# TensorE accumulates a unit before it packs the third and fourth part of the next tile

## The diff under test

In a unit that packs a tile, TensorE's work on parts 2 and 3 (counted from 0) moves from ahead of the piece's transposes and the accumulation to behind the accumulation, ahead of the piece's sum. Nothing else changes.

```diff
                 if k in PIECE_AT:
                     begin_piece(k)
-                if scan:
-                    pack_part(SCAN_AT[k] + 1, 2)
-                    pack_part(SCAN_AT[k] + 1, 3)
                 piece = k in PIECE_AT and PIECE_AT[k][1] is not None
                 if piece:
                     turn_piece(k)
                 pe.wait_ge(weighted, k + 1)
                 for s in range(SIZES[k]):
                     last = nc.tensor.matmul(acc[:, c * D:(c + 1) * D], ident[:], kv[:, START[k] + s, D:2 * D],
                                             start=(s == 0), stop=(s == SIZES[k] - 1))
                 last.then_inc(summed, 1)
+                if scan:
+                    pack_part(SCAN_AT[k] + 1, 2)
+                    pack_part(SCAN_AT[k] + 1, 3)
                 if piece:
                     sum_piece(k)
```

## The computation

```python
q = (x @ Wq + bq).reshape(n, H, C)
k = (x @ Wk + bk).reshape(n, H, C)
v = (x @ Wv + bv).reshape(n, H, C)
attn = einsum('nhc,mhc->hnm', q, k) / sqrt(C)
neg = where(adj == 0.0, -inf, attn)
e = where(adj == 0.0, 0.0, exp(neg - max(neg)))
alpha = e / sum(e)
out = einsum('hnm,mhc->hnc', alpha, v)
x_r = x @ Ws + bs
beta = sigmoid(concat([out, x_r, out - x_r]) @ Wb)
return layernorm(x + beta * x_r + (1 - beta) * out)
```

## Baseline

| | before |
|---|---|
| time, median of 3 runs | 2195.66 us (2176.19 to 2198.16) |
| the profiled execution | 2184.46 us, span 2182.6 us |
| TensorE matmul busy | 1142.0 us (52%) |
| VectorE busy | 1313.5 us (60%) |
| ScalarE busy | 834.6 us (38%) |
| GpSimd busy | 1202.7 us (55%) |
| granted TensorE clock, mean | 0.676 |

### Profiler output for the unedited kernel

One profiled execution on the slowest core, in us unless ns is written; L12 is line 12 of the kernel. 1 busy time (PEld: TensorE's weight loads), 2 busy tenths in 40 slices (PEclk: granted clock), 3 DMA queues, 4 the chain that ended last, 5 costly groups with the idle time before them and its releaser, 6 DMA issues.

```text
span 2182.6 us, 19935 instructions
## 1 busy us (share of the span) xinstructions
PE 1142.0 (52%) x4648; PEld 693.8 (32%) x4708; DVE 1313.5 (60%) x3330; ACT 834.6 (38%) x1581; POOL 1202.7 (55%) x1745
## 2 busy tenths in 40 slices
PE   6215444576456745457556434764485563342444
PEld 5103223344224423234234222433152241231233
DVE  5668666586556775356656553646384766754355
ACT  2324232244534453334635343553464563230112
POOL 4535636656466646674664566456626554656362
PEclk9557667576767666667667767766586786565565
DMA  9729636476657656565676646675577575213130
GB/s 346 294 84 307 228 136 219 147 258 216 240 181 270 239 197 219 179 239 214 226 269 219 246 147 246 228 259 176 210 269 261 182 290 186 82 60 94 53 88 28
DMA packets 129220, 438.45 MB, mean 201 GB/s; under 512 B 25319, under 2 KB 60606, under 8 KB 96334
## 3 DMA queue, kind: packets, MB, share of 16 engines
q1 hardware_dynamic: 74718, 297.15, 37.1%
q0 software_dynamic: 53808, 135.83, 20.1%
q10 hardware_dynamic: 576, 4.19, 0.5%
HBM read 417.69 MB, written 19.44 MB: 200 GB/s over the span
## 4 chain that ended last, share of the span: by engine, by line
DVE 25%; issue 24%; PE 21%; another core or an unknown queue 10%; DVEq 9%; ACT 8%; ACTq 1%; POOL 0%; DMA 0%; POOLq 0%
PE s_ps_w L764 6%; PE s_acc L911 5%; DVE s_raw L1126 4%; DVE s_kv L1124 3%; ACT s_mask L935 3%; DVE s_wtop L1164 3%; DVEq L1163 3%; ACT s_diag L952 3%; DVE s_kv L1146 2%; PE s_ps_key L809 2%; PE s_ps_key L827 2%; DVE s_top L1208 1%; DVEq L1313 1%; DVE s_d_max L1324 1%
## 5 line engine op out<-in xcount | busy, mean ns | idle before, releaser
L734 POOL DMA_INDIRECT s_kv<-kv_rows,s_rec_in x1057 | 1053.4, 997 | 719.8 <-issue 335.0
L764 PE MATMUL s_ps_w<-s_mask,s_bit_w 128*128 128x512 bf16 x1001 | 369.4, 519 | 286.1 <-ACT s_mask L935 192.2
L935 ACT ACTIVATE s_mask<-s_adj_in 128x2048 bf16<-128x2048 f32 x252 | 478.1, 1899 | 71.0 <-remote 31.7
L911 PE MATMUL s_acc<-s_kv,ident 128*128 128x128 f32 x2114 | 331.5, 319 | 259.6 <-issue 192.4
L911 PEld LDWEIGHTS s_acc<-s_kv,ident 128*128 128x128 f32 x2114 | 315.7, 234 | 277.7 <-issue 196.8
L764 PEld LDWEIGHTS s_ps_w<-s_mask,s_bit_w 128*128 128x128 bf16 x1008 | 114.5, 122 | 498.2 <-ACT s_mask L935 238.8
L959 ACT COPY s_xs<-s_ps_x 128x128 f32<-128x128 f32 x63 | 16.4, 260 | 407.6 <-PE s_ps_x L786 209.1
L827 PE MATMUL s_ps_key<-s_d_v,s_d_wT 128*128 128x32 f32 x512 | 87.1, 308 | 152.1 <-issue 143.4
L715 POOL DMA_INDIRECT out_rows<-s_yout,s_rec_in x63 | 64.7, 1026 | 174.6 <-ACT s_yout L988 160.8
L1124 DVE TENSOR_TENSOR s_kv<-s_kv,s_ps_q 128x1792 f32<-128x1792 f32 (+17 forms) x76 | 152.7, 2009 | 9.9 <-issue 8.4
L1126 DVE TENSOR_REDUCE s_raw<-s_kv 128x56 f32<-128x1792 f32 (+17 forms) x76 | 152.6, 2007 | 10.1 <-issue 4.8
(11 more groups left out here) (258 smaller groups left out, 1525.3 us busy)
## 6 DMA issues: line engine op xcount, KB each, us to landing
s_adj_in<-in_adj SPq DMA_DIRECT2D x248, 1024.0 KB
s_kv<-kv_rows,s_rec_in POOLq DMA_INDIRECT x1057
kv_rows<-s_kv SPq DMA_DIRECT2D x16, 512.0 KB, 7.6
s_rec_in<-node_records SPq DMA_DIRECT2D x62, 106.0 KB
s_kv<-in_x_cols SPq DMA_DIRECT2D x4, 1024.0 KB, 8.4
s_adj_in<-in_adj ACTq DMA_DIRECT2D x4, 1024.0 KB
s_d_in<-in_x_cols SPq DMA_DIRECT2D x8, 512.0 KB
s_d_v<-kv_rows SPq DMA_DIRECT2D x8, 512.0 KB
```

The source lines that it names most:

```text
L734: nc.gpsimd.indirect_dma_start(out=kv[0:n, START[k] + s], out_offset=None, in_=kv_dram[:, :], in_offset=bass.IndirectOffsetOnAxis(ap=rec_i ...
L764: last = nc.tensor.matmul(w[:], bit_w[:, slab], mask[:, k % 2, s * WORD:(s + 1) * WORD], start=False, stop=(slab == SLABS - 1))
L911: last = nc.tensor.matmul(acc[:, c * D:(c + 1) * D], ident[:], kv[:, START[k] + s, D:2 * D], start=(s == 0), stop=(s == SIZES[k] - 1))
L935: nc.scalar.activation(mask[:, q % 2], adj_in[:, q % ADJ_RING], ACT.Sign, accum_out=edges[:, t, h:h + 1]).then_inc(masked, 1)
```

## A guess before measuring

The prediction took GpSimd's gathers, with 20 stops for accumulations (238.9 us), and the other engines' loop as shared limits. A 2.7 us delay at each stop gave 54 us at most; about half, 25 us, made 2220 us, range 2170 to 2270 us.

## On the chip

Slower: a run takes 2.0% more time than it did.

The changed kernel took 2230.86 us (median of 10 runs, 2223.12 to 2236.11), the kernel before, run beside it, 2186.16 us (10 runs, 2175.33 to 2198.16). The ratio is 1.0203, with a 95% interval of 1.0173 to 1.0232: 44 us slower. The profiled execution took 2223.04 us, with a span of 2221.2 us against 2182.6 us before.

A forecast was written before the change was run, and what follows sets the result against it.

The forecast's parts named there:

- a slowdown of over 1%: Outcome for the whole kernel: slower by over 1%, chance 0.46, against 0.34 within 1% and 0.20 faster by over 1%.
- the packing lay in idle time: TensorE before the accumulation: packing parts three and four fills time otherwise idle, so moving it brings the accumulation forward by nothing.
- the unit that the prediction read: One unit's timeline: packing from 1187.27 for 1.89 us, weighting ends at 1190.72, accumulation runs 1191.15 to 1194.22.
- ScalarE's next masks would be held: ScalarE, two mask buffers: the next mask needs part three packed, now at about 1195.2, so it starts 2.9 us later.
- the exponential of the next unit would move by 2.7 us: ScalarE after two masks of 3.9 us: the exponential moves from 1196.77 to about 1199.5, 2.7 us later.
- a tight unit: A unit where the 2.7 us delay counts; it vanishes where GpSimd is ahead or VectorE sorts.
- 25 us would be lost: Whole kernel: about half of at most 54 us taken as lost, 25 us, which makes 2220 us.
- 20 stops: Places where GpSimd stops gathering for an accumulation, 238.9 us in all; only there can a delay reach the end.
- the 54 us: Claimed most that could be lost: one tight unit, 2.7 us, for each of GpSimd's 20 stops.
- an accumulation ahead of a late mask might free slots sooner: TensorE where an adjacency load is late: accumulating at once frees value slots sooner and lets gathers go on; 2155 us.
- The rival: Strongest way to the other side: earlier accumulation at late adjacency loads, ending at 2155 us; faster by over 1%, chance 0.20.
- The 40 us: Part given back of ScalarE's 71.0 us idle before its masks, 31.7 us of it put down to loads; ends at 2155 us.

## Review

### Why the prediction was right, and where it fell short

The prediction was slower, 2220 us, in a range of 2170 to 2270 us; the kernel took 2230.86 us, 44 us more than the 2186.16 us measured beside it (ratio 1.0203, 1.0173 to 1.0232).

The main cause of the outcome is that TensorE's packing of parts 2 and 3 moved out of time in which TensorE waited for the weighted values anyway, and into the stretch right behind the accumulation, in which ScalarE waits for TensorE. The start of the accumulation gained next to nothing by it: from the end of a weighting to the first matmul of its accumulation it was 55.2 us before and 46.5 us after, summed over all 76, and TensorE's wait for weighted values rose from 67.0 us to 146.7 us. At the same time GpSimd, which gathers for the units ahead, stopped 287.2 us instead of 238.9 us for accumulations. The loss has three parts: masks held up, 0.8 to 1.0% (18 to 21 us); the dense piece's sum and the spread of keys held up, 0.68% (15 us); and 0.53% (12 us) whose cause is open. The shares are differences between successive kernels, so they add up by construction. By the intervals of the ratios the first two are uncertain by some 0.4 to 0.5% to either side and the last by 0.25% (an estimate).

The time fell well inside the range, and the way was right, but the range was 100 us wide and a slowdown of over 1% had a chance of 0.46. The size was not right.

- **That the packing lay in idle time, so that the accumulation would gain nothing.** Right. In the unit that the prediction read, the accumulation started 0.43 us behind the weighting before and 1.25 us behind it after. It came later because the piece's transposes ahead of it took 1.97 us in place of 1.10 us.
- **That ScalarE's next masks would be held, having two buffers.** Right, and shown twice. ScalarE's idle time before its masks went from 71.0 us to 482.4 us; four mask buffers cut it to 18.9 us and took the loss from 2.03% to 1.21%, where four buffers in the kernel before changed nothing (ratio 1.0008). A wait that held the masks in the kernel before, with TensorE's order untouched, cost 0.96% (0.60 to 1.32) by itself; it held them for somewhat less, 378.4 us of idle time.
- **That the exponential of the next unit would move by 2.7 us in a tight unit.** It moved by 3.7 us in the unit that was read: from 6.1 us to 9.8 us behind the end of the weighting. The accumulation starts later and takes 3.53 us for 26 matmuls instead of 3.07 us.
- **That 25 us would be lost, half of 2.7 us at each of 20 stops.** This is the term that was mis-sized: the whole measured 44 us. For the held masks, the only thing it priced, 25 us is near the 18 to 21 us measured, but that is in part luck: no row gave the half, and the 54 us that it halves were no upper bound, as one unit already lost 3.7 us. What was left out is that the packing also stands ahead of other work that ScalarE waits for, in the same in-order chain. With four buffers and the piece's sum and the keys put ahead of the packing, the ratio fell from 1.0121 to 1.0053; which of the two did it no run separates. Putting the next rows' transpose ahead too changed nothing (again 1.0053).
- **That an accumulation ahead of a late mask might free slots sooner, down to 2155 us.** It did not show: the stops of GpSimd grew in place of shrinking. Some accumulations did end sooner: from the end of the weighting to the last matmul, summed over all 76, it was 540.7 us before and 483.8 us after, mostly by a few that had issued slowly (the fourth took 28.1 us before and 11.7 us after). The loss is what is left in spite of that. The rival also rested on a misread row. It took 31.7 us of ScalarE's idle time before its masks for late loads, but the row gives these to "remote", a releaser that the profile can't name, and the line of the same masks gives only 12.5 us to loads. With four buffers in the kernel before, "remote" is gone from these waits, so most of them were not for loads. The 40 us that the rival gave back are more than either figure.
- **What was not in the prediction: the clock.** Behind idle time TensorE accumulated at a lower granted clock here. The windows of the accumulation in that unit, before and after (length, busy time of PE, PEld, DVE, ACT, POOL, granted clock, DMA share, GB/s):

```profile
1191.15:1194.22 3.07, 3.07 (x31) 3.07 (x29) 2.70 (x7) 2.87 (x4) 0.00 (x0) 1.00 0.14 52
```

```profile
1216.90:1220.40 3.50, 3.50 (x28) 3.47 (x28) 3.27 (x5) 1.01 (x1) 0.00 (x0) 0.86 0.01 2
```

The granted clock is 1.00 of the full 2.4 GHz in the first, and 0.86 in the second, which holds time at the 1.2 GHz level. Ahead of the first TensorE had packed, at a granted clock of 1.00 (1187.20 to 1191.15). Ahead of the second it had mostly waited, with 2.79 us of idle time just before the piece's transposes, and the granted clock was 0.75 (1212.00 to 1216.90). The median matmul of the accumulation went from 275 ns to 417 ns, and their sum from 331.5 us to 374.6 us. The Trainium skill, page "TensorE: Matmul & The Clock Gate", section "Part 1: The HAM clock gate", says that the throttled state is the default and that "activity releases the throttle"; these windows agree with it. Whether those 43 us are on the path is not shown. 11 matmuls without use per unit, put where the packing had been, brought the sum from 383.3 us to 354.3 us in the kernel with four buffers and the piece's sum and the keys ahead of the packing, but the time rose to a ratio of 1.0164, so they cost more than they gave back. The trace of that kernel without them speaks against the clock: over 1095 us, from the 16th unit to the 54th, its accumulations took 194.6 us against 159.0 us, and it lost 0.4 us against the kernel before.
- **The 12 us that are left.** With four buffers and the piece's sum and the keys ahead of the packing, 0.53% are left. In the profiled execution most of them (11.8 of 18.6 us) arise in one stretch, between the weightings of the 14th and the 16th unit: 84.2 us against 72.4 us in the kernel before, and 83.9 us in the changed kernel. ScalarE stands still in it for 38.8 us (18.8 us before), nearly all of it with its input ready. Why, no run shows.

### What to carry to other kernels

Before moving work of an in-order engine out of the way of an urgent result, read whether that engine idles just ahead of the result: if it does, the work was free there, and behind the result it stands ahead of everything that other engines wait for next. List all of these and not just the first: here taking the mask wait away (482.4 us to 18.9 us) moved most of it to the next wait (163.7 us to 503.4 us) and returned 0.8 of 2.0 per cent. And before blaming a slower clock for what is left, line up the same unit's times in both traces: a loss that comes of the clock should grow all along, and here 11.8 of 18.6 us came in one stretch. The Trainium skill, page "Perfetto Trace Analysis", section "Identifying Performance Opportunities", says that a gap repeating on the engine that should be saturated can mean too few buffers. ScalarE, busy for 38% of the span, is not such an engine here, and the buffers were 0.8 to 1.0 of the 2.0 per cent.

### What the runs showed of the hardware

Matmuls nobody waits for are not free in this kernel. Eleven of 128x384 (649 records, 156.7 us in all by the page when placed behind the accumulation) cost 1.5% behind it, and 1.1% ahead of it (there behind two waits for masks), where TensorE otherwise waits; put ahead of it in the changed kernel they cost 0.5%, not clear of noise. The mean granted clock of the profiled span was higher for it (0.701 to 0.708, against 0.662 to 0.679 in the kernels without), and still the kernels were slower. With the filling ahead, the idle time before the accumulation that the profile calls issue rose from 169.4 us to 250.3 us. What holds the issue up then wasn't tried.

An engine can stand still though nothing that it waits for is missing, as far as the trace shows. With the packing behind the accumulation, four mask buffers and the piece's sum and the keys ahead of the packing, ScalarE started a copy at 631.12 us whose input TensorE had finished at 593.28 us, 37.8 us earlier, and the profile named no releaser; in the kernel before the same copy came 17.8 us behind its input.

One-byte masks cost nothing and gained nothing by themselves: 1898 ns for a mask of 128x2048 in either type, and a ratio of 1.0008 (0.9986 to 1.0029) for the whole kernel.
